# Two transformer layers on one core: down-projections moved behind the attention, and the last attention's maxima taken partly inside its exponential loop

## The chip, the cores and the metric

The kernel runs on one core of a Trainium2 chip. Its time is the device time of one execution in microseconds; the number compared is the median over several runs. Five engines work side by side, each with its own queue of instructions in a fixed order: TensorE (PE: matmuls and transposes), VectorE (DVE), ScalarE (ACT: activation functions and copies), GpSimd (POOL) and SyncE (SP, which here only issues DMAs). They wait for each other by semaphores that the kernel writes out by hand.

## The reference

The input is 8 sequences of 512 tokens with 128 channels, all float32. Four sublayers follow one another, each of the form x = x + layernorm(f(layernorm(x))):

```
a  causal attention, 16 heads of 64, 4 key heads, rotary positions, then a projection
b  mixture of experts: softmax router, 2 of 8 experts per token, plus one shared expert,
   each expert gelu(x W1 + b1) W2 + b2 with 512 hidden units
c  attention without mask, 16 heads of 8 channels, 512 keys, no output projection
d  mixture of experts: two-layer router, 2 of 4 experts, the same expert form
```

The kernel computes every expert for every token and weighs it with a combining weight that is zero for experts not chosen.

## The kernel before, in words

A sequence is held as four blocks of 128 tokens. For each of the 8 sequences there are the sublayers a to d, and the kernel runs different sublayers of neighbouring sequences side by side, so that TensorE always has something to do. There is no scheduler: each engine's list is written out, in the functions printed below, and the order in those lists is the order of the work.

One turn of the main loop (i = 1 to 6) has three phases. `phase_b(i, i-1)` runs the nine experts of b (eight routed ones and, as number 8, the shared one) for sequence i beside the attention c of sequence i-1. First TensorE makes the score maxima of c in 16 quads: four heads at a time, four matmuls with 32 rows each into four PSUM banks (L635), one VectorE maximum over 128x2048 (L1190). Between the quads it does the experts' ups (x W1, L704, into a ring of three banks, read by ScalarE's gelu, L944) and downs (hidden W2, L712, one piece for each block of tokens, four pieces an expert, summed by VectorE with the combining weight into `acc`, L1296). `interleave` lays out this order. After the last quad VectorE splits the maxima into two parts (`c_max_split`), TensorE turns them into rows (`c_turn`), ScalarE copies these to `mrow`, and between and behind these TensorE does the last two experts' downs. Then comes the attention's second pass, `c_main`: 32 scores with the maxima subtracted by a matmul (L659, L663), one exponential of 128x1024 each on ScalarE (L934), and 16 groups of weighted values (L675), copied out by VectorE (L1203). `c_out` transposes them (L694) and VectorE normalises twice.

`phase_a(i+1, "d", i-1)` then does the projections and rotations of a for sequence i+1 beside three experts of d for sequence i-1. TensorE makes five pairs of projections (L473, L479; pair 3 uses PSUM bank 2, pair 4 the banks 0 and 1), the transposes of d's normalised tokens (L459), d's router (L740, L749) and the experts. VectorE makes for each pair a rotation of two products (L1122, L1123); GpSimd adds these up, ScalarE takes the high part of the result, VectorE the low part (L1130), and DMAs reorder both through memory. The fourth rotation must be over before TensorE projects pair 4. `bridge` ends the turn.

After the loop comes the end: `phase_end(6, 7)` runs d of sequence 6 beside the attention c of sequence 7, with the same `interleave` for four experts; then d of sequence 7 stands alone. TensorE has eight PSUM banks; in the exponential loop six of them hold three scores, and two hold the weighted values.

The residual of d lies in x3. GpSimd copies it from x2 (`c_residual`) once the output of the sequence before has left x3.

## Time and profile before

| | us |
|---|---|
| median of 3 runs (2051.18 to 2056.54) | 2052.28 |
| the profiled execution | 2050.15 |
| its span, first to last instruction | 2048.1 |
| TensorE matmuls busy | 1908.5 (93%) |
| VectorE busy | 1286.5 (63%) |
| ScalarE busy | 1131.8 (55%) |
| GpSimd busy | 270.5 (13%) |

A busy share is a mean over the whole span. Matmuls are pipelined, so a busy TensorE is not one at its peak, and the granted clock says how fast it may run: 1.00 is full, 0.50 half. A float32 matmul shows as two rows of matmul in the trace; one piece of down is four matmuls and so eight rows. What ended an engine's idle time stands in square brackets behind a row.

### The profile page before, as it was taken

To read this page: it belongs to the slowest core of one execution; us is meant where nothing else is said; L and a number is where in the kernel's file an instruction comes from. 1 tells how busy PE (TensorE), PEld (TensorE's weight loads), DVE (VectorE), ACT (ScalarE), POOL (GpSimd) and SP (SyncE) were. 2 spreads that over 40 slices of the span, in tenths; PEclk is the share of its full clock that TensorE was granted. 3 is DMA by queue.
4 is the path that set the end of the run, shared out by engine and by line. 5 is a ranking of instruction groups with operands and counts; after the bars stand their busy time and mean duration, and the time that the engine had idled before them with its cause. 6 is when DMAs were issued, how large, how long until landed. Compare 5 with 4: busy or idle time off the path is not lost.

```text
span 2048.1 us, 31964 instructions
## 1 busy us (share of the span) xinstructions
PE 1908.5 (93%) x12224; PEld 1197.0 (58%) x12224; DVE 1286.5 (63%) x3097; ACT 1131.8 (55%) x2141; POOL 270.5 (13%) x401
## 2 busy tenths in 40 slices
PE   5999999999998999999999999999999899998687
PEld 2657666466663676637765566646666367663334
DVE  4872857378574776657764686737857477663723
ACT  2834753658436664467546575365743666446062
POOL 4030010030101201030100301003010220101001
PEclk7999999999999999999999999999999999999598
DMA  6726000052000700016000340005200070000000
GB/s 177 239 69 164 1 6 1 1 165 63 11 1 1 210 18 11 1 48 180 6 6 1 107 120 11 1 1 165 63 11 1 1 218 10 6 1 1 0 6 6
DMA packets 45938, 107.95 MB, mean 53 GB/s; under 512 B 7117, under 2 KB 8154, under 8 KB 45274
## 3 DMA queue, kind: packets, MB, share of 16 engines
q1 hardware_dynamic: 45114, 103.81, 17.7%
q8 instruction: 97, 1.59, 0.3%
q0 software_dynamic: 672, 2.10, 0.3%
q14 instruction: 55, 0.45, 0.1%
HBM read 61.85 MB, written 44.04 MB: 52 GB/s over the span
## 4 chain that ended last, share of the span: by engine, by line
PE 71%; DVE 12%; ACT 8%; issue 4%; DMA 2%; POOL 2%; SPq 0%; DVEq 0%; POOLq 0%; ACTq 0%
PE ps L712 17%; PE ps L704 16%; PE ps L528 6%; PE ps L537 6%; ACT pt L934 4%; PE ps L513 3%; PE ps L675 3%; PE ps L547 3%; PE ps L635 3%; PE ps L514 3%; DVE pb L1145 2%; DVE nm L1190 2%; DMA rotated<-lo 2%; DVE nm L1136 2%; PE ps L659 1%
## 5 line engine op out<-in xcount | busy, mean ns | idle before, releaser
L944 ACT ACTIVATE hid<-ps,f0b 128x512 f32<-128x512 f32 x288 | 196.3, 688 | 307.1 <-PE ps L704 287.5
L1190 DVE TENSOR_REDUCE nm<-ps 128x4 f32<-128x2048 f32 x128 | 293.1, 2290 | 75.0 <-PE ps L635 75.0
L894 ACT ACTIVATE pb<-ps,nm 128x128 f32<-128x128 f32 (+3 forms) x512 | 268.6, 532 | 122.6 <-DVE nm L1136 121.8
L712 PEld LDWEIGHTS ps<-f0w,hid 128*128 128x128 f32 x2304 | 269.4, 192 | 36.2 <-issue 33.5
L712 PE MATMUL ps<-f0w,hid 128*128 128x128 f32 x2304 | 285.0, 278 | 0.0
L1136 DVE TENSOR_REDUCE nm<-ps 128x1 f32<-128x128 f32 (+3 forms) x512 | 233.2, 486 | 64.7 <-PE ps L514 58.4
L934 ACT ACTIVATE pt<-ps 128x1024 f32<-128x1024 f32 x256 | 239.8, 1023 | 43.4 <-PE ps L663 43.4
L704 PE MATMUL ps<-xta,f0w 128*128 128x512 f32 x504 | 239.3, 606 | 2.2 <-ACT xta L871 2.2
L341 POOL TENSOR_SCALAR rstd<-mv 128x2 f32<-128x2 f32 x128 | 28.0, 219 | 1598.6 <-DVE mv L1075 1596.2
L1296 DVE SCALAR_TENSOR_TENSOR acc<-ps,comb,acc 128x128 f32<-128x128 f32 x416 | 116.9, 344 | 137.6 <-PE ps L712 137.3
L513 PE MATMUL ps<-ks,qs 128*128 128x128 f32 (+3 forms) x512 | 201.6, 396 | 0.0
L528 PE MATMUL ps<-ident,pb 128*128 128x128 f32 x1280 | 169.2, 280 | 8.2 <-DVE pb L1145 8.2
L514 PE MATMUL ps<-ks,qs 128*128 128x128 f32 (+3 forms) x512 | 166.5, 325 | 0.0
L1145 DVE TENSOR_SCALAR pb<-pb,rsum 128x128 f32<-128x128 f32 (+3 forms) x512 | 163.2, 383 | 4.5
L528 PEld LDWEIGHTS ps<-ident,pb 128*128 128x128 f32 x1280 | 140.5, 143 | 42.7 <-DVE pb L1145 33.8
L537 PE MATMUL ps<-ptt,v 128*64 128x512 f32 (+3 forms) x1024 | 164.3, 444 | 0.0
L944 ACT ACTIVATE hid<-ps,f1b 128x512 f32<-128x512 f32 x128 | 87.2, 687 | 138.0 <-PE ps L704 122.0
L675 PE MATMUL ps<-pt,vs 128*9 128x512 f32 x1024 | 133.9, 595 | 20.4 <-ACT pt L934 13.9
L704 PEld LDWEIGHTS ps<-xta,f0w 128*128 128x128 f32 x504 | 87.9, 190 | 91.6 <-issue 81.2
L1203 DVE COPY zt<-ps 128x512 f32<-128x512 f32 x32 | 22.2, 692 | 177.6 <-PE ps L675 177.6
L712 PEld LDWEIGHTS ps<-f1w,hid 128*128 128x128 f32 x1024 | 124.0, 198 | 15.3 <-issue 9.9
L511 PE MATMUL ps<-maskb,identb 128*128 128x128 bf16 x512 | 117.3, 229 | 14.4 <-DMA qs<-rotated 6.8
(153 smaller groups left out, 2722.0 us busy)
## 6 DMA issues: line engine op xcount, KB each, us to landing
qs<-rotated SPq DMA_DIRECT2D x128, 256.0 KB, 5.0
rotated<-hi SPq DMA_DIRECT2D x40, 512.0 KB, 6.1
rotated<-lo SPq DMA_DIRECT2D x40, 512.0 KB, 6.4
ks<-rotated SPq DMA_DIRECT2D x64, 192.0 KB, 7.1
f0w<-f0w SPq DMA_DIRECT2D x2, 2304.0 KB
ks<-rotated SPq DMA_DIRECT2D x64, 64.0 KB, 1.9
x<-x SPq DMA_DIRECT2D x9, 256.0 KB, 2.7
f1w<-f1w SPq DMA_DIRECT2D x2, 1024.0 KB
```

The costliest lines, as they stand in the source:

```text
L513: pe.matmul(s, q, ks1[:, h // 4, 0:n], start=False, stop=False, skip_group_check=True)
L514: pe.matmul(s, q, ks2[:, h // 4, 0:n], start=False, stop=True, skip_group_check=True).then_inc(a_s, 1)
L528: last = pe.transpose(ps[:, bank, col:col + P], pb[:, h % 2, SEG[i] + P * kb:SEG[i] + P * kb + P], ident[:])
L537: last = pe.matmul(ps[64 * s:64 * s + 64, 7, P * kb:T], v0[:, kb, D0 * kv:D0 * kv + D0], ptt[:, (2 * j + s) % 3, TSEG[kb]:TSEG[kb] + n], s ...
L704: pe.matmul(ps[:, 4 + u % RING, :], g["w1"][:, e, m * P:m * P + P], xt_tile(k, b)[:], start=True, stop=True).then_inc(f_h[k], 1)
L712: last = pe.matmul(ps[:, y_bank(k, b, e), m * P:m * P + P], hid[e % 2][:, f, m * P:m * P + P], g["w2"][:, e, f, :], start=(f == 0), stop=( ...
L894: act.activation(pb[:, h % 2, SEG[i]:SEG[i] + n], ps[:, u % 4, 0:n], ACT.Exp, bias=nm[:, u % 8:u % 8 + 1], accum_out=sums[:, h % 2, i:i + ...
L934: act.activation(pt1[:, w % 4], ps[:, bank:bank + 2, :], ACT.Exp, scale=SC1).then_inc(c_exp, 1)
L944: act.activation(hid[e % 2][:, m, :], ps[:, 4 + u % RING, :], ACT.Gelu_apprx_tanh if k == "b" else ACT.Gelu, bias=g["b1"][:, e, m:m + 1]). ...
L1136: dve.tensor_reduce(nm[:, u % 8:u % 8 + 1], ps[:, u % 4, 0:P * (u % NB + 1)], AX_X, ALU.max, negate=True).then_inc(a_nm, 1)
L1145: last = dve.tensor_scalar(seg, seg, rsum[:, h % 2, i:i + 1], None, ALU.mult)
L1190: dve.tensor_reduce(nm1[:, i, :, hq], ps[:, 0:GROUPS, :], AX_X, ALU.max, negate=True).then_inc(c_nm, 1)
```

## The change

Two things are changed in the kernel's lists.

First, for the sequences 1 to 6 of b (`put_off`), five pieces of down-projection leave the stage ahead of c's exponential loop. The last piece of expert 7 goes between the third and fourth score of the loop. The four pieces of the shared expert go to `phase_a`, between and around the two halves of d's transposes, into bank 2; pair 3 of the projections moves behind d's router, since it needs that bank. VectorE's sum of that expert, the statistics and the scaling of b's closing normalisation (`b_out`), which stood beside the loop, go between the rotations; GpSimd's part moves behind its third rotation.

On TensorE, in the turn i = 6, these rows stood between the projections and the router of d (`zt` is the attention's result, `xta` the tokens for a, `xn` those normalised for d, `r1w` the router's weights):

```order
L694 MATMUL ps<-ident,zt 128x128 x16
L479 MATMUL ps<-xta,wkb 128x512
L485 MATMUL ps<-wv_53,xta 128x256 x2
L473 MATMUL ps<-xta,wqa 128x512
L479 MATMUL ps<-xta,wqb 128x512
L485 MATMUL ps<-wv_53,xta 128x256 x2
L473 MATMUL ps<-xta,wqa 128x512
L479 MATMUL ps<-xta,wqb 128x512
L473 MATMUL ps<-xta,wqa 128x512
L459 MATMUL ps<-ident,xn 128x128 x4
L740 MATMUL ps<-xtb,r1w_72 128x512 x2
L479 MATMUL ps<-xta,wqb 128x512
```

On TensorE now, from the last projection ahead of the transposes (`f0w`, `hid` are the shared expert's weights and hidden units):

```order
L525 MATMUL ps<-xta,wqb 128x512
L764 MATMUL ps<-f0w_61,hid_101 128x128 x8
L497 MATMUL ps<-ident,xn 128x128 x2
L764 MATMUL ps<-f0w_61,hid_101 128x128 x4
L497 MATMUL ps<-ident,xn 128x128 x2
L764 MATMUL ps<-f0w_61,hid_101 128x128 x4
L792 MATMUL ps<-xtb,r1w_72 128x512 x2
L519 MATMUL ps<-xta,wqa 128x512
L525 MATMUL ps<-xta,wqb 128x512
```

Sixteen matmuls stand around the two halves of the transposes, and the first projection of pair 3 has moved behind the router.

On VectorE the same place had, from the normalised tokens on, four rotations (two products each into `prods`) with one low part between:

```order
L1094 TENSOR_SCALAR xn<-x_82,mv,rstd 128x128 x4
L1122 TENSOR_TENSOR prods_104<-ps,turns 128x1024
L1123 TENSOR_TENSOR prods_104<-ps,turns 128x1024
L1122 TENSOR_TENSOR prods_107<-ps,turns 128x1024
L1123 TENSOR_TENSOR prods_107<-ps,turns 128x1024
L1122 TENSOR_TENSOR prods_104<-ps,turns 128x1024
L1123 TENSOR_TENSOR prods_104<-ps,turns 128x1024
L1130 TENSOR_TENSOR lo<-oab,hi 128x1024
L1122 TENSOR_TENSOR prods_107<-ps,turns 128x1024
L1123 TENSOR_TENSOR prods_107<-ps,turns 128x1024
```

On VectorE now, from behind the first rotation to the fourth:

```order
L1513 SCALAR_TENSOR_TENSOR acc<-ps,comb,acc 128x128 x4
L1336 TENSOR_TENSOR prods_107<-ps,turns 128x1024
L1337 TENSOR_TENSOR prods_107<-ps,turns 128x1024
L1336 TENSOR_TENSOR prods_104<-ps,turns 128x1024
L1337 TENSOR_TENSOR prods_104<-ps,turns 128x1024
L1344 TENSOR_TENSOR lo<-oab,hi 128x1024
L1285 BN_STATS st<-acc 128x6 x2
L1289 BN_AGGR mv<-st 128x2 x2
L1285 BN_STATS st<-acc 128x6 x2
L1289 BN_AGGR mv<-st 128x2 x2
L1336 TENSOR_TENSOR prods_107<-ps,turns 128x1024
L1337 TENSOR_TENSOR prods_107<-ps,turns 128x1024
```

The sum stands behind the first rotation, the statistics (`st`, `mv`) ahead of the fourth; the scaling, not shown, stands behind the router's selection and the next low part.

Second, `phase_end` is written anew. The stacks of c's queries and keys come first, while d's tokens are normalised. Only eight quads stay ahead of the loop, those of the first two groups of heads, with three of d's four experts between them. The maxima of the other two groups are taken inside the exponential loop as 32 singles, one head and block each, through the banks 0 and 1, two of them ahead of the loop. The loop's scores have two pairs of banks where they had three, the weighted values one bank where they had two. The fourth expert's ups and downs come behind the loop, around `c_out`. The last sequence's residual lies in x0 instead of x3.

On TensorE the loop was entered like this (`nmw` are the split maxima, `hid` the hidden units of the last two experts, `pt` the exponentials):

```order
L644 MATMUL ps<-ident,nmw 128x128 x4
L712 MATMUL ps<-f1w_70,hid_101 128x128 x8
L712 MATMUL ps<-f1w_70,hid_105 128x128 x16
L659 MATMUL ps<-qst,kst 128x512 x2
L663 MATMUL ps<-mrow,turn 128x512 x2
L659 MATMUL ps<-qst,kst 128x512 x2
L663 MATMUL ps<-mrow,turn 128x512 x2
```

On TensorE now, from the last expert ahead of the loop to its second step (L908 are the singles):

```order
L764 MATMUL ps<-f1w_70,hid_101 128x128 x16
L918 MATMUL ps<-ident,nmw 128x128 x4
L908 MATMUL ps<-kst,qst 128x512 x2
L934 MATMUL ps<-qst,kst 128x512 x2
L938 MATMUL ps<-mrow,turn 128x512 x2
L934 MATMUL ps<-qst,kst 128x512 x2
L938 MATMUL ps<-mrow,turn 128x512 x2
L908 MATMUL ps<-kst,qst 128x512 x2
L934 MATMUL ps<-qst,kst 128x512 x2
L938 MATMUL ps<-mrow,turn 128x512 x2
L908 MATMUL ps<-kst,qst 128x512 x2
L934 MATMUL ps<-qst,kst 128x512 x2
```

Pairs of singles stand between the scores, where before only scores and weighted values were. The core of the diff:

```diff
+def put_off(k, b):
+    return k == "b" and 1 <= b < NSEQ - 1
...
+    if put_off(k, b):
+        tail = tail[:NB - 1]
     return order + [("split", 0, 0)] + tail[:NB // 2] + [("turn", 0, 0)] + tail[NB // 2:]
...
+            if ending(k, b):
+                return 4 + u % 2 if u < 3 * NF else u - 3 * NF
+            return 4 + u % RING
...
@@ GpSimd, phase_a
                 a_rope(a, 0, NG - 1)
+                if put_off("b", a - 1):
+                    norm_scale("bo", a - 1)
                 routing(k, n)
...
@@ TensorE, c_main
                         scores(2 * y)
+                        if y == 1 and put_off(k, n):
+                            piece(k, n, "down", E0 - 1, NB - 1)
                         scores(2 * y + 1)
...
@@ TensorE, phase_a
-                a_first(a, 3)
-                to_channels(k, n)
                 if k == "d":
+                    pe.wait_ge(a_v, 2 * a + 2)
+                    piece("b", a - 1, "down", E0, 0)
+                    piece("b", a - 1, "down", E0, 1)
+                    to_channels_half(k, n, 0)
+                    piece("b", a - 1, "down", E0, 2)
+                    to_channels_half(k, n, 1)
+                    piece("b", a - 1, "down", E0, 3)
                     d_router(n, a)
-                    a_second(a, 3)
+                    a_pair(a, 3)
...
@@ TensorE, phase_end
+            def singles(v, count):
+                for n in range(v, v + count):
+                    hq, i, g = 2 + n // (NB * GROUPS), n // GROUPS % NB, n % GROUPS
+                    rows = slice(32 * g, 32 * g + 32)
+                    if n >= 2:
+                        pe.wait_ge(e_nm, n - 1)
+                    pe.matmul(ps[:, n % 2, :], qst[rows, hq, i * P:i * P + P], kst[rows, hq, :],
+                              start=True, stop=True).then_inc(e_s1, 1)
...
@@ TensorE, main_end
+                    if w >= 2:
+                        pe.wait_ge(c_exp, 32 * b + w - 1)
...
+                for y in range(16 + 1):
+                    if y < 16:
+                        scores(2 * y)
+                        if y in range(1, 8):
+                            singles(4 * y, 2)
+                        scores(2 * y + 1)
+                    if y >= 1:
+                        weighted_values(y - 1)
+                    if y < 8:
+                        singles(4 * y + 2, 2)
+                    if y == 5:
+                        turn_rows(b, 1)
+                    if y == 9:
+                        turn_rows(b, 2)
...
@@ VectorE, phase_a
                 for p in range(NG):
                     a_rotate(a, p)
+                    if p == 0 and late:
+                        piece("b", a - 1, "down", E0, NB - 1)
                     if p == 2:
                         a_low(a, 0)
+                        if late:
+                            b_out_stats(a - 1)
                 routing_select(k, n)
                 a_low(a, 1)
+                if late:
+                    b_out_scale(a - 1)
                 routing_weights(k, n)
...
@@ VectorE, phase_end
+                for y in range(1, 8):
+                    if y == 4:
+                        split(c, 2, 3, 1)
+                    singles(4 * y, 2)
+                    if y == 4:
+                        columns(0)
+                    singles(4 * y + 2, 2)
+                split(c, 3, 4, 2)
+                for hg in range(1, 4):
+                    columns(hg)
+                c_out(c)
+                norm_in("d", c)
+                summed(E1 - 1)
+                d_out(d)
```

## Rows read from the trace of the kernel before

**Rows 1.** The page's slices: busy tenths of TensorE, its granted clock, 40 slices.
```profile
PE   5999999999998999999999999999999899998687
PEclk7999999999999999999999999999999999999598
```

**Rows 2.** Windows at the end: stretch, length, busy us (count) by engine, clock, DMA.
```profile
core 0: us, PE busy (x) PEld busy (x) DVE busy (x) ACT busy (x) POOL busy (x), PEclk, DMA share, GB/s
1900.00:1910.00 10.00, 6.41 (x16) 1.87 (x16) 7.28 (x4) 1.37 (x2) 0.00 (x0) 0.55 0.00 0
1960.00:1970.00 10.00, 8.93 (x81) 2.44 (x84) 3.75 (x15) 10.00 (x12) 3.08 (x6) 1.00 0.08 29
```

**Rows 3.** Timeline of TensorE, turn 6: start, us, what, [idle before <-releaser].
```profile
1583.59 5.52 PE L712 MATMUL ps<-f0w,hid 128*128 128x128 f32 x48
1589.05 0.52 PE L659 MATMUL ps<-qst,kst 32*128 32x512 f32 x4
...
1631.94 0.44 PE L459 MATMUL ps<-ident,xn 128*128 128x128 f32 x2 [1.37 <-DVE xn L1094]
1632.94 0.44 PE L459 MATMUL ps<-ident,xn 128*128 128x128 f32 x2 [0.56 <-DVE xn L1094]
1634.06 3.21 PE L740 MATMUL ps<-xtb,r1w 128*128 128x512 f32 x4 [0.69 <-ACT xtb L871]
...
1643.72 1.04 PE L473 MATMUL ps<-xta,wqa 128*128 128x512 f32 x2
...
1651.57 0.60 PE L719 MATMUL ps<-ident,comb 128*4 128x128 f32 x4
```

**Rows 4.** Timeline of VectorE in the same turn.
```profile
1585.58 1.13 DVE L1296 SCALAR_TENSOR_TENSOR acc<-ps,comb,acc 128x128 f32<-128x128 f32 x4 [4.25 <-PE ps L712]
...
1590.32 0.49 DVE L1071 BATCH_NORM_STATS2 st<-acc 128x6 f32<-128x128 f32 x2
...
1591.63 0.25 DVE L1075 BATCH_NORM_AGGREGATE mv<-st 128x2 f32<-128x6 f32 x2
...
1637.83 1.23 DVE L1122 TENSOR_TENSOR prods<-ps,turns 128x1024 f32<-128x1024 f32 x1 [0.42 <-POOL oab L354]
...
1642.36 1.22 DVE L1123 TENSOR_TENSOR prods<-ps,turns 128x1024 f32<-128x1024 f32 x1
...
1647.96 0.72 DVE L1278 TENSOR_TENSOR comb<-rt_msk,rm 128x16 f32<-128x16 f32 x1
```

**Rows 5.** Windows of TensorE in turns 5 and 6: busy us (count), clock, DMA.
```profile
1385.00:1390.00 5.00, 3.35 (x10) 1.00 0.00 0
...
1635.00:1640.00 5.00, 5.00 (x14) 0.68 0.05 20
```

**Rows 6.** Timeline of TensorE at the end.
```profile
1868.44 1.05 PE L600 MATMUL ps<-w1v,xtb 128*128 128x128 f32 x8
...
1877.60 3.42 PE L740 MATMUL ps<-xtb,r1w 128*128 128x512 f32 x4 [0.78 <-ACT xtb L871]
...
1887.02 3.70 PE L704 MATMUL ps<-xtb,f1w 128*128 128x512 f32 x8
...
1962.18 0.52 PE L659 MATMUL ps<-qst,kst 32*128 32x512 f32 x4
...
1963.04 1.05 PE L675 MATMUL ps<-pt,vs 128*9 128x512 f32 x8
...
1991.09 1.96 PE L694 MATMUL ps<-ident,zt 128*128 128x128 f32 x16 [0.81 <-DVE zt L1203]
...
2003.69 3.54 PE L740 MATMUL ps<-xtb,r1w 128*128 128x512 f32 x4 [0.69 <-ACT xtb L871]
```

**Rows 7.** Timeline of VectorE at the end, one of 16 maxima.
```profile
1902.83 2.29 DVE L1190 TENSOR_REDUCE nm<-ps 128x4 f32<-128x2048 f32 x1 [0.91 <-PE ps L635]
```

**Rows 8.** Groups by form, VectorE: maximum over 512, count, busy us, mean ns.
```profile
L1136 DVE TENSOR_REDUCE nm<-ps 128x1 f32<-128x512 f32 x128 | 87.2, 682 | 0.0
```

**Rows 9.** Timeline of ScalarE: the last attention's 32 exponentials.
```profile
1959.21 29.97 ACT L934 ACTIVATE pt<-ps 128x1024 f32<-128x1024 f32 x32 [5.43 <-PE ps L663]
```

More of the change, by code:

```diff
@@ L826, in phase_b, with quad @@
                 experts_and_attention("b", b, c, 2, following)
-            def phase_end(d, c):
+            def quad(c, v):
+                hq, i = v // NB, v % NB
+                if v == 0:
+                    pe.wait_ge(c_qst, HQ * c + HQ)
+                    pe.wait_ge(c_kst, HQ * c + HQ)
+                else:
+                    pe.wait_ge(c_nm, QUADS * c + v)
+                for g in range(GROUPS):
+                    rows = slice(32 * g, 32 * g + 32)
+                    last = pe.matmul(ps[:, g, :], qst[rows, hq, i * P:i * P + P], kst[rows, hq, :],
+                                     start=True, stop=True)
+                last.then_inc(c_s1, 1)
@@ L830, in phase_end, with pieces_of @@
+            def phase_end(d, c):
+                pieces = expert_pieces(E1)
+                ups = [p for p in pieces if p[0] == "up"]
+                downs = [p for p in pieces if p[0] == "down"]
+                def pieces_of(some):
+                    for what, e, m in some:
+                        piece("d", d, what, e, m)
                 c_project(c)
@@ L832, in phase_end @@
                 c_project_values(c)
+                for u in range(len(STACKS)):
+                    c_stacks(c, u)
+                quad(c, 0)
                 to_channels("d", d)
-                pe.wait_ge(c_lo, c + 1)
                 d_router(d)
-                d_logits(d, expert_pieces(E1))
-                experts_and_attention("d", d, c, 2, None)
+                quad(c, 1)
+                d_logits(d, ups)
+                pieces_of(ups[2:4])
+                quad(c, 2)
+                pieces_of(ups[4:8])
+                quad(c, 3)
+                pieces_of(downs[:3])
+                piece("d", d, "weights", 0, 0)
+                quad(c, 4)
+                piece("d", d, "bias", 0, 0)
+                pieces_of(downs[3:4])
+                quad(c, 5)
+                pieces_of(ups[8:12])
+                quad(c, 6)
+                pieces_of(downs[4:8])
+                quad(c, 7)
+                pieces_of(downs[8:12])
+                turn_rows(c, 0)
+                singles(0, 2)
+                main_end(c, d)
+                pe.wait_ge(e_nm, SINGLES)
+                pieces_of(ups[12:13])
+                c_out(c)
+                pe.wait_ge(c_mrow, c + 3)
+                pe.wait_ge(c_exp, 32 * c + 32)
+                pieces_of(ups[13:16])
+                pieces_of(downs[12:16])
             pe.wait_ge(s_ident, 16)
@@ L1039, in _ @@
             c_values(NSEQ - 1)
+            stacks_end(NSEQ - 1)
             copy_channels("d", NSEQ - 2)
             d_router(NSEQ - 2)
[L1042 removed]
+            for u in range(3 * NF):
+                if u == 2 * NF:
+                    piece("d", NSEQ - 2, "weights", 0, 0)
+                piece("d", NSEQ - 2, "up", u // NF, u % NF)
+            exp_table()
+            main_end(NSEQ - 1)
+            for m in range(NF):
+                piece("d", NSEQ - 2, "up", E1 - 1, m)
             copy_channels("d", NSEQ - 1)
@@ new lines, in singles, with split @@
+            def singles(v, count):
+                for n in range(v, v + count):
+                    hq, i, g = 2 + n // (NB * GROUPS), n // GROUPS % NB, n % GROUPS
+                    dve.wait_ge(e_s1, n + 1)
+                    dve.tensor_reduce(nm1e[:, i, g, hq:hq + 1], ps[:, n % 2, :], AX_X, ALU.max,
+                                      negate=True).then_inc(e_nm, 1)
+            def split(c, first, end, n):
+                if n == 0:
+                    dve.wait_ge(c_nm, QUADS * c + 2 * NB)
+                else:
+                    dve.wait_ge(e_nm, NB * GROUPS * n)
+                    dve.wait_ge(c_mt_ps, c + n)
+                high = nmw[:, :, :, 2 * first:2 * end:2]
+                link("c", c, dve.tensor_copy(high, nm1e[:, :, :, first:end]))
+                dve.tensor_tensor(nmw[:, :, :, 2 * first + 1:2 * end:2], nm1e[:, :, :, first:end],
+                                  high.bitcast(F32), ALU.subtract).then_inc(c_nmp, 1)
```

215 lines of the change are left out of this document (169 added, 46 removed).

## The prediction

> **What bounds the kernel now.** I read the slices of the page first, then the 10 us windows of the last 180 us, then the timelines of TensorE and VectorE. The slices say that TensorE is 90% busy or more nearly everywhere, so that elsewhere only work taken off it or waits filled on it count; the weak spot is the end, where the busy digit falls to 6 and the granted clock to 0.5 in one slice [rows 1]. The windows show that place: from 1900 us TensorE is 64% busy at half clock (1.2 of 2.4 GHz) while VectorE is 73% busy, and at 1960 ScalarE is at 100% [rows 2]. So the last attention runs in two serial stages: sixteen maxima, each 2.29 us of VectorE and a 0.91 us wait for TensorE [rows 7], sixteen times 3.2 us or 51 us, the length of a slice; then 32 exponentials on ScalarE, 29.97 us [rows 9], with VectorE nearly free. TensorE is otherwise empty twice, between 1869.5 and the router at 1877.60 and between 1993 and the router at 2003.69 [rows 6], where a normalisation chain runs on VectorE and GpSimd.
>
> The second place is the interior, six times the same. TensorE ends a dense stage with 48 rows of down-projection (six pieces, 5.46 us to the next row, 0.91 each), and only then may the attention's scores begin; later it waits 1.37, 0.56 and 0.69 us for normalised tokens, and right behind that the router's four rows take 3.2 us, where two ups of the same shape take 1.8 at full clock (eight rows, 3.70 us, are four ups) [rows 3, 6]. The granted clock says why: 0.68 in that stretch, in another of the six phases 1.00 [rows 5]. What releases the last query projection (1643.72) is the fourth rotation on VectorE, which ends at 1643.6 [rows 3, 4].
>
> **Part one, the interior (six times).** Five pieces leave the stage ahead of the attention. 40 rows at 0.91 us for 8 is 4.5 us: scores, exponentials and all behind them start that much earlier. One piece goes between the third and fourth score of the attention, where TensorE waits for the first exponential anyway; I cost it at nothing, and if that cover were gone it is 0.9. The other four go to the transposes of the third layer. There 1.37+0.56+0.69 = 2.6 us are free, so 3.6 us of pieces put the router about 0.5 us late; but if the clock stays up there the router takes 1.8 and not 3.2, and TensorE is ready for the last query projection earlier than before.
>
> VectorE pays, though. Its sum (four operations, 1.13 us) now stands between the first two rotations, its statistics (first to last 1590.32 to 1591.88, 1.56 us) ahead of the fourth, and its scaling (four operations like those of the sum and two additions, about 1.9, an estimate) ahead of the routing weights [rows 4]. Up to the fourth rotation that is 1.13+1.56 less a 0.42 wait for GpSimd that it covers: 2.2 us later. TensorE, ScalarE's high parts and the DMA behind them all shift by this 2.2. The weights come 4.2 us later on VectorE, but TensorE, itself 2.2 late, asks for them some 3 us after they are ready now (1651.6 against 1648.7 [rows 3, 4]), so that they don't decide by about 1 us. Net gain 4.5 - 2.2 = 2.3 each, 13.8 for six. Bounds: 4.5 each (27) if all of VectorE's extra is hidden, and -0.1 each if its whole 4.6 lands on the chain; I take 13.8, since the rotation chain is the nearest row.
>
> GpSimd's queue: the normalisation for these sums now stands behind three rotations and ahead of the routing exponent. Its inputs are there by then, and the scaling that needs it comes 3 us later.
>
> **Part two, the end.** TensorE is free from 1869.5 [rows 6]. VectorE splits the keys right after its first statistics (about 1871; 1.2 us, as an operation of 128x1024 takes [rows 4]), which makes the normalisation 0.65 later. Eight copies of stacks on ScalarE at half an exponential's 0.94 us [rows 9] and three rounds of selection on TensorE then end near 1877.4. So dense work begins where it does now, at 1877.6 [rows 6]; the idle stretch pays for the stacks.
>
> From there to the loop TensorE does, in order: eight quads at 0.43 (3.4); transposes and their copy (2.0); the router at half clock as now (3.3); twelve ups and twelve downs at 0.92 each (3.70 us for four ups, 5.52 for six downs; 22.1) [rows 3, 6]; logits, weights and bias, 3.1, an estimate by the lengths of like rows; handoffs to VectorE and ScalarE 1.5, also an estimate. 35.4 us, to 1913.0. The eight maxima (8x2.29 = 18.3) and the sums lie beside that. Turning the rows and copying them: 1.1. The loop starts at 1914.1, and now at 1958.4, 0.8 ahead of the first exponential at 1959.21 [rows 9]: **44.3 us earlier**.
>
> The loop itself becomes longer. It has 32 exponentials as before, but 30 single maxima of 128x512 beside them, each 0.68 us [rows 8], through two banks, four per step, in steps 0 to 7. One step by hand, from the issue of a pair: first result after 0.55 (a score row of 0.5 and the handoff), the reductions end at 1.23 and 1.83; the next pair may only be issued at 1.28 and 1.88; then a score (0.56) and the weighted values (1.0) [rows 6]; the period is 3.6 us where ScalarE needs 1.87. Six such steps (2 to 7) are 21.8, the two first ones with the sum of expert 2 between them 5.4, the scores and values that follow 2.3, a turn and a copy 0.7. From there two score banks (before three) and this order give about 2.1 for each of eight steps, 16.6. Together 46.8 against 31.9 now (1958.4 to 1990.3, the z transposes at 1991.09 less their wait of 0.81 [rows 6]): **14.9 us lost**. Bounds: 32 if the singles hide under the exponentials, 60 if the clock falls; I take 46.8.
>
> The tail after that is the same chain, from the z transposes at 1991.09 to the end 57 us, but the last expert's ups and downs of the sequence before stand in its wait, and if the clock stays up for them the router's 3.5 us [rows 6] become 1.8, the transposes a third shorter: **1.9 gained**. VectorE's sum and normalisation of that expert (5 us) lie in its wait for the logits.
>
> Sum: -13.8 - 44.3 + 14.9 - 1.9 = -45.1. The profiled execution took 2050.15 us, 2.05 more than its span; that gives 2005.0. The median of the runs is 2.1 above the profiled one, so 2007.
>
> **Rivals.** (1) The clock falls in the loop. TensorE then works 2.6 of 3.6 us in short groups. Against: in one phase of the interior 67% busy in 5 us kept 1.00 [rows 5]. For: the maxima stage now stays at half clock with 64% [rows 1, 2]. At half clock a step is 5.4 and not 3.6: seven times 1.8, 12.7 lost, 2020. The Trainium skill, "TensorE: Matmul & The Clock Gate", section "A second HAM failure mode: psum-queue depth-cycling", says that cycling through banks with small idles between groups makes the clock swing between its levels. By that rule the loop would be this rival; the trace's own stage of alternating maxima agrees, the present exponential loop (1.00 at 89% busy) does not decide it.
>
> (2) VectorE gives back all of part one: the 4.6 us that it takes on lie on the chain of rotations, routing weights and the second high part. For: the chain decides there already. Against: the 1 us of slack at the weights. 13.8 lost, 2021.
>
> (3) The singles hide, and the loop stays at 32: -15, 1992. Against it stands the wait for two banks.
>
> (4) Slower than before: the low clock stays from 1877 to the z transposes, as it does now through the slice at 0.5 [rows 1]. The 30 us of TensorE work ahead of the loop then cost 30 more, the seven steps 12.7, the later ones (1.7 us of work at full clock) 11: 54 against 45.1 gained, 2061. It decides only where over four fifths of that stretch are low. Against: ahead of the loop TensorE has its pieces between all maxima, and the dense work behind the maxima brought the clock back, 1.00 in the window from 1960 [rows 2].
>
> (5) The change doesn't do what it says: the singles delay the exponentials by as much as the maxima took. That would need 6 us more a step; within a few us of now.
>
> **How the numbers follow.** Forecast 0.60 (own range 1999 to 2015), (1) 0.22, (2) 0.08, (3) 0.05, (4) 0.03, (5) 0.02. The range 1993 to 2027 holds the forecast, (1) and (2) with their errors, and most of what lies between the forecast and (3). Faster by over 0.3%, about what a measurement of this kernel can tell, is the forecast and (1) to (3), 0.95; same is (5), 0.02; slower (4), 0.03.
>
> **What would show it.** Right: six phases with the last query projection 24 us after the z transposes begin and not 22, each attention starting 4.5 us sooner; the end loop 44 to 50 us long with ScalarE idle in its first half and VectorE's 512-wide reductions in pairs with a wait between; the granted clock 1.00 in the last router. Wrong: router weights of the third layer waited for by TensorE (rival 2), 0.5 in the loop's windows (rival 1), a loop start after 1920 less the shift of part one, or exponentials back to back from the first step (rival 3).

## The result, and the profile after

The changed kernel takes 2027.62 us (median of 4 runs, 2025.51 to 2029.69), the kernel before 2053.08 in the same comparison: a ratio of 0.9877 (95% interval 0.9865 to 0.9889), 25 us faster. The prediction said 2007 and a range of 1993 to 2027, so the sign was right, the time lies just above the range, and little more than half of the gain came. The profiled execution took 2028.65 us, its span is 2026.6, 21.5 less than before.

The page's slices (TensorE's busy tenths and its granted clock) show that the weak end has filled, and that the clock digit is 8 and 7 in two slices there, where one stood at 5 [rows 1]:

```profile
PE   4999999999999999999999999999999999998997
PEclk7999999999999999999999999999999999999879
```

The windows of the last 160 us (stretch, length, busy us and counts by engine, granted clock, DMA) answer to [rows 2]:

```profile
core 0: us, PE busy (x) PEld busy (x) DVE busy (x) ACT busy (x) POOL busy (x), PEclk, DMA share, GB/s
1900.00:1910.00 10.00, 9.13 (x75) 7.72 (x74) 6.48 (x9) 2.86 (x4) 0.00 (x0) 1.00 0.01 2
1910.00:1920.00 10.00, 8.79 (x47) 3.33 (x45) 6.18 (x12) 5.52 (x6) 0.00 (x0) 0.73 0.00 0
1920.00:1930.00 10.00, 9.30 (x41) 2.70 (x40) 5.04 (x8) 3.81 (x4) 0.00 (x0) 0.50 0.00 0
...
1940.00:1950.00 10.00, 9.65 (x49) 3.30 (x48) 4.84 (x8) 4.70 (x6) 0.00 (x0) 0.50 0.00 1
1950.00:1960.00 10.00, 9.61 (x74) 3.00 (x76) 1.79 (x5) 8.37 (x10) 0.00 (x0) 0.90 0.00 1
```

The maxima stage before the loop now runs at 1.00 and 91% busy, where it stood at 0.55 and 64%. The loop that follows has the low clock instead: 0.50, 1.2 of 2.4 GHz, from about 1914.6 to 1952 (0.73 and 0.90 are the means of the windows in which it falls and comes back). TensorE is 93 to 97% busy there, because its rows take twice as long, and ScalarE, which is to bound this loop, is 38 and 47% busy in the two windows shown at 0.50.

TensorE's timeline through the end (start, us, line, operation, idle before and what released it; L897 is a four-head maximum, L908 the single maxima, L934 the scores, L950 the weighted values, L745 the z transposes, L792 the last router) answers to [rows 6]:

```profile
1873.22 0.80 PE L897 MATMUL ps<-kst,qst 32*128 32x512 f32 x4 [1.27 <-ACT kst L1202]
...
1911.37 0.51 PE L934 MATMUL ps<-qst,kst 32*128 32x512 f32 x4 [0.26 <-ACT mrow L1209]
...
1921.02 1.89 PE L950 MATMUL ps<-pt,vs 128*9 128x512 f32 x8
...
1924.42 1.38 PE L908 MATMUL ps<-kst,qst 32*128 32x512 f32 x2 [0.35 <-DVE nm1e L1608]
...
1926.17 1.90 PE L950 MATMUL ps<-pt,vs 128*9 128x512 f32 x8
...
1969.92 1.91 PE L745 MATMUL ps<-ident,zt 128*128 128x128 f32 x16
...
1982.23 3.27 PE L792 MATMUL ps<-xta,r1w 128*128 128x512 f32 x4 [0.69 <-ACT xta L1047]
```

A step of the loop is 1926.17 - 1921.02 = 5.15 us and TensorE waits only 0.35 in it: at this clock TensorE is the bound. The timelines of VectorE and of ScalarE show that both wait for it in every step:

```profile
1923.67 1.29 DVE L1608 TENSOR_REDUCE nm1e<-ps 128x1 f32<-128x512 f32 x2 [2.29 <-PE ps L908]
```
```profile
1924.12 1.02 ACT L1221 ACTIVATE pt<-ps 128x1024 f32<-128x1024 f32 x1 [1.96 <-PE ps L938]
```

In the interior, the same turn as in [rows 3], TensorE now reads so (L764 down-projections, L705 scores, L792 router, L519 the last query projection, L771 the router weights, L557 the next attention's first scores):

```profile
1578.25 1.95 PE L764 MATMUL ps<-f0w,hid 128*128 128x128 f32 x16
...
1581.46 0.51 PE L705 MATMUL ps<-qst,kst 32*128 32x512 f32 x4
...
1626.75 2.10 PE L792 MATMUL ps<-xtb,r1w 128*128 128x512 f32 x4
...
1638.40 1.12 PE L519 MATMUL ps<-xta,wqa 128*128 128x512 f32 x2 [1.89 <-DVE prods L1337]
...
1646.91 0.60 PE L771 MATMUL ps<-ident,comb 128*4 128x128 f32 x4 [0.41 <-DVE comb L1495]
...
1656.53 0.22 PE L557 MATMUL ps<-maskb,identb 128*128 128x128 bf16 x1
```

The 48 rows ahead of the attention are gone (16 and, further on, 8 are left), and the router has its full-clock length, 2.10 and not 3.21 (2.10 or 2.11 in all six turns now; before, 3.2 to 3.8 in four and 2.26 in two). The last query projection starts 24.1 us after the z transposes (1614.3), before 21.9; the first scores of the next attention start 42.2 us after them, before 39.4 (this row of the kernel before, from 1621.8):

```profile
1661.18 0.22 PE L511 MATMUL ps<-maskb,identb 128*128 128x128 bf16 x1
```

New is the wait of 0.41 for the weights. VectorE in that stretch (L1513 the sum, L1285 the statistics, L1344 a low part, L1322 and L1325 the scaling, L1495 the weights) answers to [rows 4]; GpSimd stands below it:

```profile
1627.59 1.12 DVE L1513 SCALAR_TENSOR_TENSOR acc<-ps,comb,acc 128x128 f32<-128x128 f32 x4
...
1634.56 0.47 DVE L1285 BATCH_NORM_STATS2 st<-acc 128x6 f32<-128x128 f32 x2
...
1640.78 1.22 DVE L1344 TENSOR_TENSOR lo<-oab,hi 128x1024 fp32r<-128x1024 f32 x1
1641.93 1.60 DVE L1322 TENSOR_SCALAR acc<-acc,mv,rstd 128x128 f32<-128x128 f32 x2
1643.56 1.39 DVE L1325 TENSOR_TENSOR x<-x,acc 128x256 f32<-128x256 f32 x1
1644.88 0.59 DVE L1322 TENSOR_SCALAR acc<-acc,mv,rstd 128x128 f32<-128x128 f32 x2
1645.50 0.42 DVE L1325 TENSOR_TENSOR x<-x,acc 128x256 f32<-128x256 f32 x1
...
1646.68 0.18 DVE L1495 TENSOR_TENSOR comb<-rt_msk,rm 128x16 f32<-128x16 f32 x1
```
```profile
1639.25 2.91 POOL L413 TENSOR_TENSOR rt_ex<-euler,rt_lg 128x16 f32<-128x16 f32 x1
1642.18 1.27 POOL L390 TENSOR_TENSOR oab<-prods 128x512 f32<-128x512 f32 x1
1643.41 1.27 POOL L391 TENSOR_TENSOR oab<-prods 128x512 f32<-128x512 f32 x1
```

The first pair of scalings takes 1.60 us, the second 0.59; the first addition takes 1.39, the second 0.42. Of the first pair, one takes 0.34 beside the end of GpSimd's exponent and the other 1.35 beside GpSimd's first addition; VectorE's addition of 1.39 stands beside GpSimd's second. The low part ahead of them lies wholly beside the exponent and keeps 1.22, the length it has beside an idle GpSimd. So it is GpSimd's two additions that stretch the scaling; two of the expectations below name the exponent, which does not.

The rest of the comparison rests on where the z transposes start. A put-off turn shows in the gap that ends with its attention:

| kernel | first | gaps to the 2nd .. 7th | to the last | last to end |
|---|---|---|---|---|
| before | 406.4 | 243.5 242.8 243.7 242.7 242.7 243.1 | 126.2 | 57.0 |
| changed | 406.5 | 241.3 241.2 242.0 242.4 240.9 245.3 | 110.3 | 56.7 |

In this execution the changed kernel was 4.5 us late before anything in it differs (its second four-head maximum in the first interior turn starts at 319.0, before at 314.6; the granted clock from 100 to 150 us is 0.93, before 0.97). So the first gain of 4.3 us is hidden in the first column, and the seventh transposes (1859.6, before 1864.9) come 5.3 + 4.5 = 9.8 us earlier for six turns.

### The profile page after: what moved, and what is told of

Read it like the earlier page. It is cut to its first block, busy times and chain, and to the rows that moved or that the text cites. A ratio compares the mean times of both kernels' runs of the same rounds, so it can differ in the third digit from the quotient of the medians.

```text
span 2026.6 us, 32037 instructions
## 1 busy us (share of the span) xinstructions
PE 1915.4 (95%) x12232; PEld 1199.8 (59%) x12232; DVE 1295.9 (64%) x3123; ACT 1136.7 (56%) x2145; POOL 269.9 (13%) x401
## 4 chain that ended last, share of the span: by engine, by line
PE 72%; DVE 16%; ACT 6%; issue 4%; POOL 1%; DMA 1%; SPq 0%; DVEq 0%; POOLq 0%; ACTq 0%
PE ps L764 17%; PE ps L756 16%; PE ps L574 6%; PE ps L583 6%; PE ps L559 3%; PE ps L724 3%; ACT pt L1110 3%; PE ps L593 3%; PE ps L560 3%; DVE pb L1359 2%; PE ps L681 2%; DVE nm L1350 2%; PE ps L705 2%; DVE acc L1513 1%; DVE prods L1336 1%
## 5 line engine op out<-in xcount | busy, mean ns | idle before, releaser
L1404 DVE TENSOR_REDUCE nm<-ps 128x4 f32<-128x2048 f32 x112 | 256.4, 2290 | 62.4 <-PE ps L681 62.4
L764 PEld LDWEIGHTS ps<-f0w,hid 128*128 128x128 f32 x2304 | 271.8, 192 | 41.3 <-issue 38.5
L764 PE MATMUL ps<-f0w,hid 128*128 128x128 f32 x2304 | 289.6, 279 | 0.0
L1110 ACT ACTIVATE pt<-ps 128x1024 f32<-128x1024 f32 x224 | 210.0, 1024 | 11.7 <-PE ps L709 11.2
L1513 DVE SCALAR_TENSOR_TENSOR acc<-ps,comb,acc 128x128 f32<-128x128 f32 x416 | 116.8, 343 | 125.0 <-PE ps L764 124.7
L724 PE MATMUL ps<-pt,vs 128*9 128x512 f32 x896 | 117.1, 595 | 15.7 <-ACT pt L1110 10.7
L557 PE MATMUL ps<-maskb,identb 128*128 128x128 bf16 x512 | 117.7, 230 | 14.8 <-DMA qs<-rotated 7.9
L764 PEld LDWEIGHTS ps<-f1w,hid 128*128 128x128 f32 x1024 | 119.0, 192 | 15.4 <-issue 8.8
L764 PE MATMUL ps<-f1w,hid 128*128 128x128 f32 x1024 | 122.5, 277 | 3.7 <-ACT hid L1122 2.8
```

Source lines behind the costliest of these rows:

```text
L764: last = pe.matmul(ps[:, y_bank(k, b, e), m * P:m * P + P], hid[e % 2][:, f, m * P:m * P + P], g["w2"][:, e, f, :], start=(f == 0), stop=( ...
L1110: act.activation(pt1[:, w % 4], ps[:, bank:bank + 2, :], ACT.Exp, scale=SC1).then_inc(c_exp, 1)
L1404: dve.tensor_reduce(nm1[:, i, :, hq], ps[:, 0:GROUPS, :], AX_X, ALU.max, negate=True).then_inc(c_nm, 1)
```

## The experiments

Two theories for the end: the *clock theory* (the low clock of the loop is the loss, TensorE at 1.2 GHz bounds the step) and the *bank theory* (the handoff of two banks between TensorE and VectorE bounds it, whatever the clock). Two for the interior: the *chain theory* (VectorE's statistics ahead of the fourth rotation and the late weights) and its rival, that another wait lies behind them.

**Each part alone.** One kernel has the new interior and the end of the kernel before, the other the new end and the interior of the kernel before; of the diffs against the changed kernel, VectorE's part:

```diff
-            phase_end(NSEQ - 2, NSEQ - 1)
+            norm_in_stats("d", NSEQ - 2)
+            norm_in_scale("d", NSEQ - 2)
...
+            norm_in("d", NSEQ - 1)
```
```diff
-                if put_off("b", b):
-                    piece("b", b, "down", E0 - 1, NB - 1)
-                else:
-                    b_out(b)
+                b_out(b)
```

> Part one alone on the kernel before: put-off down-projections in the six interior turns, the end as before. The changed kernel's trace shows each turn's fourth query projection 24.1 us after the z transposes instead of 21.9, the first layer's scores 42.2 instead of 39.4 after them, and 4.5 us less ahead of the attention: 1.6 us a turn. Theory A (the rotation chain with the sum and the statistics on it, and the late routing weights): 9.8 us for six, about 2043 us, ratio 0.995. The prediction's own term: 13.8 us, 2039. Rival (VectorE gives all of it back): 2053, ratio 1.000.

> Part two alone on the kernel before: the rebuilt end, the interior as before. Theory A (from the changed kernel's trace: from the last but one z transposes to the last ones 110.3 us instead of 126.1, tail 56.7 instead of 57.0): 16 us, about 2037 us, ratio 0.992, the granted clock 0.5 through most of the loop again. The prediction's terms (44.3 - 14.9 + 1.9): 31 us, 2022. If the two parts hinder each other, the gains of the two runs sum to more than the 25.5 us of both together; Theory A has them add up within 2.

Part one alone: 0.9963 (0.9950 to 0.9976), 7.6 us. Part two alone: 0.9902 (0.9885 to 0.9920), 20 us. Together 27.7, beside 25 (22.8 to 27.7) of both in one: they add. The prediction had 13.8 and 31.3; each part is short by itself.

**The loop, filled with rows that nobody reads.**

```diff
                         scores(2 * y + 1)
+                    if y == 7:
+                        pe.wait_ge(c_mrow, b + 2)
+                    if y in range(0, 8) and y != 6:
+                        filler(2)
```

A filler is a matmul of the shape of an up, into bank 2; the last step's also waits until the bank has been read.

> The changed kernel with two extra matmuls of 128x512 (the shape of an up, result unused) in seven of the first eight steps of the end's loop; nothing else is different. TensorE gets more to do. Clock theory: the loop is slow because the clock has fallen in it and TensorE at 1.2 GHz is the bound of its steps (5.15 us); with the extra rows the clock stays at 1.00, the two rows (0.96 us) stand in waits, a step takes 3.6 to 4.0, and the kernel is about 9 us faster than the changed one, 2018. Bank theory: a step is set by the handoff of two banks between TensorE and VectorE, and the clock is only a sign of it; the extra rows then cost 0.96 to 1.9 us a step, the kernel is 7 to 14 us slower than the changed one, 2034 to 2041.

Measured 0.9888 (0.9875 to 0.9902), 2030.15: no faster than the changed kernel, so the time that was expected did not come. But the step shows why. From the weighted values of one step to those of the next (L957 is the filler):

```profile
1924.54 1.05 PE L950 MATMUL ps<-pt,vs 128*9 128x512 f32 x8
...
1926.80 1.10 PE L908 MATMUL ps<-kst,qst 32*128 32x512 f32 x2 [0.54 <-DVE nm1e L1616]
...
1928.06 1.98 PE L957 MATMUL ps<-xtb,f1w 128*128 128x512 f32 x4
1929.97 1.04 PE L950 MATMUL ps<-pt,vs 128*9 128x512 f32 x8
```

5.43 us, at a granted clock of 1.00 from 1885 to 1935. Less the filler's 1.92 (1928.06 to 1929.97) a step is 3.5 us, which is the 3.6 of the prediction's step. The filler was placed where TensorE does not wait, so it paid in full for what it kept: the clock theory holds, the placing was bad.

**Half of it.** The same with one up a step.

> As the filled loop, with one extra matmul a step instead of two (0.96 us by the filled loop's rows, 1.98 for two). The filled loop's step took 5.43 us at 1.00 with 1.92 of extra rows, so 3.5 without them; the changed kernel's took 5.15 at 0.50. If one row is enough to hold the clock at 1.00, a step takes 3.5 + 0.96 = 4.5 and the kernel is some 5 us faster than the changed one, 2021 to 2023. If the clock falls all the same, the row costs up to 1.9 a step at 0.50: 2033 to 2041.

0.9846 (0.9827 to 0.9865), 6 us faster than the changed kernel with 7.4 us more of rows in it. Its window in the middle of the loop (columns as above) is at full clock, and its step is 1922.46 - 1917.89 = 4.57 us:

```profile
1920.00:1930.00 10.00, 8.35 (x45) 2.58 (x45) 6.68 (x13) 4.76 (x5) 0.00 (x0) 1.00 0.00 0
```
```profile
1917.89 1.04 PE L950 MATMUL ps<-pt,vs 128*9 128x512 f32 x8
...
1922.46 1.05 PE L950 MATMUL ps<-pt,vs 128*9 128x512 f32 x8
```

TensorE is less busy than in the changed kernel's window (8.35 beside 9.30 us), and further in the loop. From first score (1907.99) to z transposes (1961.2) are 53.2 us, and less seven fillers of 1.06, 45.8. The bank theory, by which extra rows cost 0.96 a step or more, is out.

**Without the single maxima.** The calls of `singles` and their waits leave the loop, and the split reads the first half of the heads instead.

```diff
-                        if y in range(1, 8):
-                            singles(4 * y, 2)
                         scores(2 * y + 1)
...
-                link("c", c, dve.tensor_copy(high, nm1e[:, :, :, first:end]))
+                link("c", c, dve.tensor_copy(high, nm1e[:, :, :, 0:end - first]))
```

> The changed kernel without the 32 single maxima: the maxima of the second half of the heads are left out, and those of the first half stand in their place. Clock theory: what brought the clock down in the loop is the stretch of short groups of 32 rows with the waits for two banks between them; without them the loop is the one of the kernel before, steps of 2.1 us at 1.00, from first score to z transposes 33 to 35 us instead of 58.6: 24 us faster than the changed kernel, 2003. If the order of the loop itself (pairs of scores through two pairs of banks) brings the clock down, 0.50 is seen in it too, steps take 3.4 us or more and the kernel is 10 us faster at best, 2017 or more.

0.9784 (0.9770 to 0.9799), 19 us faster and not 24. The clock is 1.00 from 1920 to the end of the loop; ahead of that it stood at 0.50 for 3.4 us (0.83 in the window from 1910 to 1920). The loop takes 40.1 us (1911.72 to 1951.8, beside 58.6 and, before, 32.7), and two steps take 4.40:

```profile
1920.41 0.49 PE L934 MATMUL ps<-qst,kst 32*128 32x512 f32 x2 [0.18 <-ACT pt L1215]
...
1924.81 0.50 PE L934 MATMUL ps<-qst,kst 32*128 32x512 f32 x2 [0.18 <-ACT pt L1215]
```

So of the 25.9 us by which the loop has grown, 7.4 are the order with two pairs of score banks instead of three (2.2 a step, the prediction had 2.1), and 18.5 the 32 singles with their clock. Taken with the 45.8 us that the loop has at 1.00, about 5.7 are the singles themselves (45.8 - 40.1) and 12.8 the clock (58.6 - 45.8): an estimate, since it holds the filler at its full price and the loop without singles has its 3.4 us of low clock.

**Work of the kernel's own as filler.** The third expert's four down-projections go into the loop, at the place of the 0.54 us wait.

```diff
-                pieces_of(downs[8:12])
                 turn_rows(c, 0)
...
                         scores(2 * y)
+                        if y < NB:
+                            piece("d", d, "down", E1 - 2, y)
```

> The changed kernel with work of its own as filler: the four down-projections of the third expert (0.92 us each) go from ahead of the loop into its first four steps, behind a step's first scores, where TensorE waits 0.54 us for a maximum in the filled loop; their sum on VectorE moves behind step 3. Clock theory: the loop starts 3.8 us earlier; the clock holds at 1.00 for four steps of 3.9 us instead of 5.15 and falls in the other four: 3.8 + 5 = 9 us faster than the changed kernel, 2018 to 2020. If one row group a step does not hold the clock, four steps take 6.6 us, and the gain of the start is given back: 2027 to 2031.

0.9835 (0.9819 to 0.9851), 8.6 us faster than the changed kernel, as expected, but not by the way expected:

```profile
1908.55 1.09 PE L918 MATMUL ps<-ident,nmw 128*128 128x128 f32 x4 [3.52 <-DVE nmw L1622]
...
1917.87 1.05 PE L950 MATMUL ps<-pt,vs 128*9 128x512 f32 x8
...
1919.74 1.16 PE L764 MATMUL ps<-f1w,hid 128*128 128x128 f32 x8
...
1921.50 1.04 PE L950 MATMUL ps<-pt,vs 128*9 128x512 f32 x8
```

The loop starts hardly earlier: TensorE waits 3.52 us for VectorE's last maximum and split, the pieces had only covered that wait. The clock falls in it (rows of double length from 1908 to 1917), comes back in the first steps with pieces, and stays in steps 4 to 7 without pieces too, where a step takes 3.5 us (1932.98 to 1936.51). So the order of the loop alone does not decide the level; in the kernel called "both" below it fell in such steps. A step with a piece takes 3.63 us: there the 0.92 cost next to nothing.

**The put-off sums, normalised later.** On VectorE the statistics go behind the routing weights and the scaling behind the fifth rotation; GpSimd's part follows.

```diff
-                        if late:
-                            b_out_stats(a - 1)
...
-                if late:
-                    b_out_scale(a - 1)
                 routing_weights(k, n)
+                if late:
+                    b_out_stats(a - 1)
                 a_rotate(a, NG)
+                if late:
+                    b_out_scale(a - 1)
```

> The changed kernel, but in the six turns VectorE's statistics of the put-off sums stand behind the routing weights instead of ahead of the fourth rotation, and their scaling behind the fifth rotation instead of ahead of the routing weights; GpSimd's normalisation of them stands behind the fourth rotation's additions. Chain theory: 1.56 us leave the chain to the fourth query projection (its wait of 1.89 us falls to about 0.4), the routing weights no longer let TensorE wait 0.41, and the scaling no longer runs beside GpSimd's 2.9 us exponent: 1.5 to 2.2 us a turn, 9 to 13 us, 2015 to 2019. Rival (another wait takes its place: the high parts on ScalarE, the experts of the third layer behind the last put-off piece, or the rotation's rows): under 3 us, 2025 or more.

0.9786 (0.9768 to 0.9805): 18.7 us faster than the changed kernel, more than expected. In the same turn TensorE's wait is 0.44 and not 1.89, the weights are not waited for, and the scaling beside an idle GpSimd has its short length:

```profile
1623.26 1.12 PE L520 MATMUL ps<-xta,wqa 128*128 128x512 f32 x2 [0.44 <-DVE prods L1338]
...
1631.20 0.60 PE L772 MATMUL ps<-ident,comb 128*4 128x128 f32 x4
```
```profile
1632.18 0.59 DVE L1323 TENSOR_SCALAR acc<-acc,mv,rstd 128x128 f32<-128x128 f32 x2
1632.81 0.42 DVE L1326 TENSOR_TENSOR x<-x,acc 128x256 f32<-128x256 f32 x1
```

The gaps are 239.3, 239.5, 239.4, 239.3, 238.9 and 245.9: 10.8 us less than the changed kernel's, the 9 to 13 expected. The other 7 of the profiled difference are start-up (2.3) and the end with its clock (110.3 to 107.3, tail 56.7 to 55.2), where the two kernels are the same: here the loop's low clock ended at about 1931, some 31 us after it began and with single maxima still to come.

**Which half of it.** Only the scaling moved.

> The half of the late normalisation: only the scaling of the put-off sums is moved behind the fifth rotation, the statistics stay ahead of the fourth. If the rotation chain is what costs (statistics 1.56 us), this gives only the 0.41 us wait for the routing weights and little more: 0.4 to 0.65 a turn, 2 to 4 us, 2022 to 2025, and the statistics are worth the other 1.6 us a turn. Rival: the scaling, which ran 2 us longer than its usual length beside GpSimd's exponent, is the main cost: 8 us or more, 2018 or less.

0.9874 (0.9841 to 0.9907): nothing gained over the changed kernel, less than the chain theory allowed. The weights are no longer waited for, yet every gap is 242.0 or more. The windows of TensorE around the fourth query projection (busy us, count, clock, DMA) tell it; first the changed kernel in turns 2 and 4, then in turn 2 this one, the late normalisation, and the loop filled with two rows, whose interior is the changed kernel's own:

```profile
669.80:681.80 12.00, 9.70 (x44) 1.00 0.60 197
...
1153.00:1165.00 12.00, 10.11 (x38) 0.86 0.59 195
```
```profile
667.40:679.40 12.00, 10.12 (x38) 0.86 0.57 197
```
```profile
665.50:677.50 12.00, 11.56 (x57) 1.00 0.59 195
```
```profile
667.00:679.00 12.00, 10.12 (x39) 0.86 0.60 195
```

In four of the changed kernel's six turns the clock stays at 1.00 behind the wait of 1.89 us (2.23 in the first turn), in two it falls (0.86 over 12 us), and of the first five gaps those two, 242.0 and 242.4, are the long ones. With the scaling moved it falls in all six. That is not the edit's doing: in the filled loop it falls in all six too, and the gaps of the two kernels agree to 0.1 (242.4, 242.4, 242.1, 242.3, 242.1, 246.4 here; 242.4, 242.3, 242.0, 242.3, 242.0, 246.4 there). Over the profiled executions of the seven kernels that have this wait, the clock fell in 24 of 42 turns. Such a turn is 1.1 us longer, and in every one of them TensorE reaches the weights late enough not to wait for them. So this run shows only that the moved scaling gives nothing where the clock has fallen; what the wait of 0.41 costs at 1.00 it does not show.

With the statistics moved the wait is 0.44, and the clock fell in none of 24 turns of four kernels. So the statistics cost twice: their 1.56 us on the chain, and a wait behind which the clock fell in some turns.

**The interior again, alone with the late normalisation.** The kernel with part one alone, with the diff of the late normalisation.

> Part one alone on the kernel before, with the late normalisation. The part alone gave 0.9963 (0.9950 to 0.9976), 7.6 us. If VectorE's statistics ahead of the fourth rotation are what it lost in the six turns, it now gives 2.2 us a turn more, 13 us: 0.990, 2032, and so more than the 13.8 us of the prediction's term. If the late normalisation gained only in the end (clock), it stays at 2040 or more.

0.9898 (0.9885 to 0.9912), 21 us: 13.3 more than part one alone, as expected, with the old end; in the profiled executions the six gaps are 11.0 us less. This settles that it is the interior that gained.

**Both cures.** The late normalisation and the real filler in one kernel; and with two edits more:

```diff
                 quad(c, 6)
-                summed(1)
                 quad(c, 7)
                 split(c, 0, 2, 0)
+                summed(1)
...
-                    bank = 3 + 2 * (w % 2)
+                    bank = pair(w)
```

The function `pair` gives the banks 0 and 1 as a third pair from w = 20 on.

> The late normalisation and the real filler together, in the changed kernel. If the two are what part one and the loop lost, and independent of each other, their gains add: 18 us for the late normalisation (of which about 11 in the gaps between the turns' z transposes, the rest in the clock of the end) and 7 for the real filler, 2002 to 2006; the late normalisation's five values went from 2005 to 2014 with the mean clock from 0.985 to 0.975, and with the filler they should lie close together, the clock 0.98 or more in all of them. Rival (the late normalisation gained in the end what the filler gains): 2008 to 2012.

> As the kernel with both, and two changes more at the end: VectorE's sum of the second expert stands behind the last four-head maxima and their split instead of ahead of them (1.05 us earlier start of the loop, if VectorE is what TensorE's 3.52 us wait ahead of the turned rows is for), and from the 21st pair of scores on the two banks of the single maxima serve as a third pair (steps 10 to 15 at 1.9 us, as in the kernel before, instead of 2.2: 2 us). 3 us faster than the kernel with both alone. Rival (these steps are bound by ScalarE's exponentials, 1.9 for two, and the waits shown are theirs): 1 us.

Both: 2004.15 us (2003.60 to 2006.46), 0.9763 (0.9750 to 0.9776), mean clock 0.983 to 0.985 in all five. With the two further edits 2002.69 (2002.30 to 2003.39), 0.9757 (0.9744 to 0.9770): the best kernel of the study, 49 us below the kernel before, and 1.5 us below the one without the two edits, half of what was expected and within the intervals. TensorE still waits 2.93 us ahead of the turned rows there (3.51 with both alone), so VectorE's sum was a small part of that wait. In both profiled executions the clock was at 0.50 for some 7 us among the steps behind the pieces (0.74 in the window from 1920 to 1930 with both): four pieces do not hold it to the end of the singles.

## Why the prediction was wrong

By its own terms, against the profiled execution:

| term | predicted | measured |
|---|---|---|
| six interior turns | -13.8 | -9.8 |
| loop starts earlier | -44.3 | -41.7 |
| loop longer | +14.9 | +25.9 |
| tail | -1.9 | -0.3 |
| start-up (nothing of the change) | 0 | +4.5 |
| span | -45.1 | -21.4 |

**The loop is the step that failed.** The prediction worked the step out at full clock, 3.6 us, and gave the low clock 0.22 as its first rival, with 5.4 a step and 12.7 us. Measured are 5.15 a step at 0.50, for some 37 us, and 11 us more than the term. The prediction's own bound for a fallen clock, 60 us from first score to z transposes, was the right number: 58.6. The hand-worked step itself was right: 3.5 where a filler kept the clock at 1.00, and 45.8 us from first score to z transposes, where 46.8 was the term. The error was in the weighing. The argument against the rival, an interior phase that kept 1.00 at 67% busy [rows 5], is one of 5 us; the nearer row was the old maxima stage, the same short groups of 32 rows with a wait behind each, which had stood at half clock [rows 2, 7]. The rule of the Trainium skill, "TensorE: Matmul & The Clock Gate", section "A second HAM failure mode: psum-queue depth-cycling", by which short idles between groups that cycle through banks make the clock swing between its levels, pointed the right way; but the trace shows a clock that stays at 0.50 for some 37 us, and no swinging.

**Part one** was mis-sized by 0.7 us a turn. Its chain was right to 0.1: the last query projection 24.1 us after the transposes where 24 was said, 2.2 later than before. The first scores behind it start 2.8 later, and there two things had been left out. "The weights don't decide by about 1 us" failed: they were ready 32.5 us after the transposes and were asked for at 32.2. The reason is the length of the scaling. The estimate was 1.9, and where GpSimd is idle it takes 2.0 (1632.18 to 1634.20); put ahead of the weights it took 4.0 (1641.93 to 1645.92), beside GpSimd's two additions. The Trainium skill, "SBUF — State Buffer", section "SBUF: two separate sides", says that VectorE and GpSimd share a port pair under an exclusive lock, where VectorE's operation is in a two-port mode or reads two SBUF inputs beside a GpSimd operation that reads SBUF, and that whoever comes second waits for the whole instruction; for the additions the trace agrees, the stretched pair and the stretched addition end 0.1 and 0.3 us behind them. For the exponent it does not: the low part, which reads two SBUF tiles, ran its usual 1.22 us beside it. The other omission was the wait itself: 1.89 us of TensorE ahead of the last query projection was taken as 2.2 us of delay and no more, and in two of six turns the clock fell behind it, 1.1 us each.

Rival 2 (VectorE gives back all) fell: 7.6 us stay in part one alone. Rival 3 (the singles hide) fell: without them the loop is 18.5 us shorter. Rivals 4 and 5 fell with the result.

**The loop's start** was right within 2.6 us. The selection and the copies of the stacks ended 1 us later than assumed, with four waits of 1.3 to 1.7 for VectorE's split and ScalarE's copies, and 0.87 of a wait for VectorE's sum was not in the list. VectorE's eight maxima, costed as lying beside TensorE's work, are in truth level with it: as soon as 3.8 us of pieces left, TensorE waited 3.5 for them.

**The tail** was right in its mechanism and failed by the clock: in the seven kernels with 1.00 in the last router (1.98 us there) it is 55.2 us, 1.8 shorter than 57.0; in the changed kernel the last router had 3.27 us and the window from 1980 a clock of 0.83.

Open remains what sets the clock's level in the loop: steps without extra work kept 1.00 in one kernel and 0.50 in others. Open is also why the same program keeps its clock in one execution and not in the next (the late scaling took 2019.5 once, with a mean clock of 0.980, and 2030.0 to 2031.9 three times, with 0.971). Open too is the last of the six gaps, 244.6 to 246.4 us in every kernel with part one: it carries the last put-off pieces without a gain of its own, but with the late normalisation that should be about 0.8 (its first scores start 40.2 us after the transposes, before 39.4) and not 2.8; ScalarE's fifth high part waits 5.1 us for its DMA there and 2.5 in the turn before, and why was not tried.

## What to carry to other kernels

Where work is taken from a dense engine and its rest is cut into short groups with waits, work out the stage at either clock, and take the clock from the stage of the trace that looks most like the new one, not from the best one. A piece of real work is worth most in such a wait: it is nearly free there, and the clock that it holds pays for the rest. When work is put off, every engine that touches it puts it off: here TensorE's pieces moved into waits, but VectorE's share of them moved onto the chain, and moving that share behind the chain gave 11 to 13 us.

## What the runs showed of the hardware that was not expected

- Adding work to TensorE made the kernel faster: seven extra matmuls of 1.06 us in the loop took 6 us off, since the granted clock was 1.00 with them and 0.50 without.
- At 1.2 GHz TensorE was 93 to 97% busy for some 37 us without the clock's return. It came back at about 1952, behind the last single maxima (1948.6); in the late normalisation's execution at about 1931, with single maxima still to come; with down-projections between the scores after some 10 us.
- A wait of 1.89 us (2.23 in the first turn) in an otherwise dense stretch was followed by the low clock in two of six turns of one execution, in six of six of another kernel with the same interior, and in 24 of 42 over seven kernels; one of 0.44 us in none of 24. A turn in which it fell is 1.1 us longer.
- A VectorE scaling of 0.34 us took 1.35 beside a GpSimd addition of 1.27 us, and an addition of 0.42 took 1.39 beside another. Beside GpSimd's exponent of 2.91 us on 16 elements a row, a scaling and a low part kept their lengths (0.34 and 1.22).
